# Scratch rows of an expert layer ordered by lane, then by slot tile

## The edit

Lane `p` of slot tile `t` is now row `78 p + t` of both scratch buffers. The three rows that one partition holds of a chunk become one run of 1536 bytes, where they were three rows of 512 bytes, 65,536 bytes apart. The slot numbers from the routing are split on VectorE into lane (`s & 127`) and tile (`s >> 7`) and put together again in the new order, in integers; the zeroing of the buffer is written in the new order too.

```diff
     def scratch(name):
         rows = [nc.dram_tensor(f"{name}{g}", [SLOT_TILES * P, D], F32, kind="Internal").ap() for g in range(GROUPS)]
-        return rows, [r.rearrange("(c u p) d -> p c u d", u=CH, p=P) for r in rows]
+        return rows, [r.rearrange("(p c u) d -> p c u d", u=CH, p=P) for r in rows]
...
+        slot_i = sb("slot_i", [P, GT, TOPK], I32)
+        slot_lane = sb("slot_lane", [P, GT, TOPK], I32)
+        slot_tile = sb("slot_tile", [P, GT, TOPK], I32)
...
             def zero_slots(g):
-                sp.dma_start(xs_rows[g].rearrange("(t p) d -> p t d", p=P),
+                sp.dma_start(xs_rows[g].rearrange("(p t) d -> p t d", p=P),
                              zeros.unsqueeze(1).broadcast_to([P, SLOT_TILES, D])).then_inc(slots_zeroed[g], 16)
...
                     link(dve.tensor_reduce(slot_f[:, a:b, :], hot_slots[:, a:b, :, :], AXX, ALU.add))
-                    dve.tensor_copy(slots[:, first + a:first + b, :], slot_f[:, a:b, :]).then_inc(slots_ready, 1)
+                    link(dve.tensor_copy(slot_i[:, a:b, :], slot_f[:, a:b, :]))
+                    dve.tensor_scalar(slot_lane[:, a:b, :], slot_i[:, a:b, :], P - 1, None, ALU.bitwise_and)
+                    link(dve.tensor_scalar(slot_tile[:, a:b, :], slot_i[:, a:b, :], 7, None,
+                                           ALU.logical_shift_right))
+                    dve.scalar_tensor_tensor(out=slots[:, first + a:first + b, :], in0=slot_lane[:, a:b, :],
+                                             scalar=float(SLOT_TILES), in1=slot_tile[:, a:b, :],
+                                             op0=ALU.mult, op1=ALU.add).then_inc(slots_ready, 1)
```

## What the kernel has to compute

```python
shared = gelu(x @ ws1 + bs1) @ ws2 + bs2
aff = softmax(x @ Wr + br)                 # 31 experts
vals, idx = top_k(aff, 3)                  # three experts for each token
for e in range(31):                        # W1, B1, W2, B2 of expert e; g its gate, 0 where not chosen
    routed += g * (gelu(x @ W1 + B1) @ W2 + B2)
return shared + routed + x

x = x + 0.5 * ffn(layernorm(x))
x = x + attention(layernorm(x))
x = x + 0.5 * ffn(layernorm(x))
```

## Where the time went without the edit

| | |
|---|---|
| time, median of three runs | 695.97 us |
| the profiled execution: its time, its span | 694.37 us, 692.6 us |
| busy: PE, PEld, DVE, ACT, POOL | 488.1, 382.2, 494.4, 246.8, 485.8 us |
| busy in scatters (line 465), in gathers (line 478) | 193.3 us, 189.1 us, 192 instructions each |
| DMA packets, of them under 2 KB | 125871, 117186 |
| DMA queues, share of 16 engines' span | q1 19.7%, q0 13.0%, q10 10.5% |
| chain that ended last, by engine | PE 29%, DVE 27%, POOL 22%, issue 12% |
| mean DMA rate, 161 to 220 us and 560 to 612 us | 220 and 234 GB/s (DMA share 0.80 and 0.84) |

### Profiler output for the unedited kernel

The page is one execution under the profiler, slowest core; times in us unless marked ns, Lnnn a source line. Parts: engine busy times, 40 slices in busy tenths (PEclk is TensorE's granted clock), DMA queues, the critical chain, the costliest instruction groups (busy, mean ns, idle before and its releaser), DMA issues.

```text
span 692.6 us, 11415 instructions
## 1 busy us (share of the span) xinstructions
PE 488.1 (70%) x2877; PEld 382.2 (55%) x2877; DVE 494.4 (71%) x1598; ACT 246.8 (36%) x713; POOL 485.8 (70%) x465
## 2 busy tenths in 40 slices
PE   3938708993997869787767798896289849989100
PEld 3736608882986446454643454566189839977000
DVE  6893816772787598898989979997767627633952
ACT  3314004670665413222421332333056616653000
POOL 3077877777777776664778666687777777777774
PEclk9975867996998798886757978995589969999655
DMA  6998118975996000000120000001189759941332
GB/s 192 304 314 260 42 53 227 271 224 145 248 263 166 7 5 19 23 16 16 46 53 9 0 16 23 24 27 51 52 243 256 229 152 258 266 138 50 96 96 63
DMA packets 125871, 85.61 MB, mean 124 GB/s; under 512 B 10270, under 2 KB 117186, under 8 KB 125826
## 3 DMA queue, kind: packets, MB, share of 16 engines
q1 hardware_dynamic: 71938, 39.45, 19.7%
q0 software_dynamic: 12288, 25.19, 13.0%
q10 hardware_dynamic: 41600, 20.45, 10.5%
HBM read 39.70 MB, written 45.35 MB: 123 GB/s over the span
## 4 chain that ended last, share of the span: by engine, by line
PE 29%; DVE 27%; POOL 22%; issue 12%; DVEq 3%; DMA 3%; ACT 2%; POOLq 0%; ACTq 0%
POOL y_tok L478 13%; POOL xs_rows L465 8%; PE bank L906 6%; PE bank L928 5%; PE bank L893 4%; DVE num_den L1375 3%; DVE hot_slots L1370 3%; PE bank L886 3%; DVEq L1240 2%; PE bank L743 2%; DVE x L1290 2%; DVE xsT L1256 1%; PE bank L970 1%; PE bank L812 1%; DVE top_id L1147 1%
## 5 line engine op out<-in xcount | busy, mean ns | idle before, releaser
L465 POOL DMA_INDIRECT xs_rows<-xn,slots x192 | 193.3, 1007 | 85.4 <-issue 55.7
L478 POOL DMA_INDIRECT y_tok<-ys_rows,slots x192 | 189.1, 985 | 56.8 <-issue 55.6
L645 ACT ACTIVATE hT<-bank,w_ring 128x128 f32<-128x128 f32 x312 | 91.8, 365 | 130.0 <-PE bank L906 126.8
L1250 DVE COPY w_ring<-experts 128x257 f32 x312 | 87.6, 323 | 38.2 <-issue 22.5
L489 POOL TENSOR_TENSOR w_ring<-qk,v_aug 128x1152 f32<-128x1152 f32 x32 | 70.8, 2214 | 54.4 <-ACT qk L564 54.1
L906 PE MATMUL bank<-xsT,w_ring 128*128 128x128 f32 x624 | 93.4, 288 | 8.8 <-DVE xsT L1256 8.7
L1256 DVE COPY xsT<-bank 128x384 f32<-128x384 f32 x104 | 57.2, 550 | 54.8 <-PE bank L886 54.2
L886 PE MATMUL bank<-ident,xs_in 128*128 128x128 f32 x312 | 54.4, 289 | 51.4 <-DMA xs_in<-xs_rows 39.1
L906 PEld LDWEIGHTS bank<-xsT,w_ring 128*128 128x128 f32 x624 | 81.8, 200 | 14.9 <-DVE xsT L1256 14.6
L893 PE MATMUL bank<-w_ring,hT 128*128 128x128 f32 x624 | 87.2, 276 | 1.2 <-ACT hT L645 1.2
L928 PE MATMUL bank<-w_ring,tri 128*128 128x360 f32 (+1 forms) x192 | 81.9, 571 | 3.2 <-POOL w_ring L489 1.8
(11 more groups left out here) (157 smaller groups left out, 763.8 us busy)
## 6 DMA issues: line engine op xcount, KB each, us to landing
xs_in<-xs_rows SPq DMA_DIRECT2D x104, 192.0 KB
ys_rows<-ys_out ACTq DMA_DIRECT2D x104, 192.0 KB
xs_rows<-ys_out SPq DMA_DIRECT2D x2, 4992.0 KB, 26.3
xs_rows<-xn,slots POOLq DMA_INDIRECT x192
y_tok<-ys_rows,slots POOLq DMA_INDIRECT x192, 2.5
out_dram<-x SPq DMA_DIRECT2D x7, 256.0 KB, 2.4
x<-in_L_attn_x_dram SPq DMA_DIRECT2D x2, 512.0 KB, 4.4
out_dram<-x SPq DMA_DIRECT2D x4, 64.0 KB, 1.6
```

The lines of the kernel that those rows point to most:

```text
L465: pool.indirect_dma_start(xs_rows[g], bass.IndirectOffsetOnAxis(slots[:, n, k:k + 1], 0), xn[:, n, :], None).then_inc(xs_scattered[g], 16)
L478: pool.indirect_dma_start(y_tok[:, g * GT + t, k, :], None, ys_rows[g], bass.IndirectOffsetOnAxis(slots[:, g * GT + t, k:k + 1], 0)).then_ ...
L645: ins = act.activation(hT[:, C % 2, u * P:(u + 1) * P], bank[2 + C % 2][:, u * P:(u + 1) * P], ACT.Gelu, bias=w_ring[:, C % RING, u, 2 * F ...
L1250: ins = dve.tensor_copy(w_ring[:, C % RING, u:u + 1, :], experts[:, bass.ds(e, 1), :])
```

## Forecast, written ahead of the run

The prediction took GpSimd's 384 serial indirect transfers and TensorE's expert chunks as bounds. Its terms, -1 (loads) - 2 (indirect relief) + 1 (first and last routing) + 2.5 (third routing), gave about +0.5 on 695.97: 696.5 us, range 690 to 703.

## Measured

The edit hardly moved the run time (+0.34%).

| | before | after |
|---|---|---|
| time, median of 20 runs each on the same chips | 694.44 us (690.63 to 699.05) | 696.88 us (694.21 to 702.07) |
| ratio, after to before, with its 95% interval | | 1.0034 [1.0017, 1.0050] |
| the profiled execution: its time, its span | 694.37, 692.6 us | 694.21, 692.5 us |
| first to last outer product (GpSimd) of the first group | 101.38 us | 98.38 us |
| first to fourth outer product of the second group | 18.55 us | 21.94 us |

A forecast was written before the change was run, and what follows sets the result against it.

The forecast's parts named there:

- GpSimd's pace is set per instruction and doesn't change: GpSimd's 384 indirect transfers: 0.958 us median per scatter, 0.944 per gather, plus about 0.3 us issue; new order takes nothing off.
- The chunk loads get cheaper for the DMA engines, but the loop doesn't wait for them: Chunk transfers: 128 runs of 1536 bytes occupy DMA engines less; TensorE waited only three times, 39.1 us, at group starts.
- A faster load is worth 0.4 us at each start, 1 us in all: Chunk load at group starts: at most part of its 2.61 us saved, perhaps 0.4 us each, 1 us in all.
- Emptier DMA engines give back 2 us of GpSimd's slow transfers: GpSimd's scatters and gathers: slow ones cost 9.4 and 7.9 us; less DMA occupation may return 2 us on the path.
- The arithmetic costs 0.5 us at the first and at the last routing: VectorE slot arithmetic, first part of first and last group: one cast becomes four operations, about 1 us together.
- Three more operations in the third routing add 2 to 3 us, because GpSimd's work holds them up: VectorE in the third routing: the cast already took 3.63 us on the chain; three more small operations may add 2 to 3 us.
- The feared slow side: Scatters and chunk transfers land worse: 144 indirect transfers behind 496 us each 0.2 us longer, 725 us; over 2% slower, chance 0.08.

## Afterwards

### Why the prediction held, and where its sum was off

The prediction was 696.5 us (690 to 703), "within 2%". The measured median is 696.88 us, 0.34% [0.17%, 0.50%] slower than before. The total was met, but the sum behind it had +0.5 us where +2.4 us was measured, and the baseline it stood on, the median of three runs, was 1.5 us above the median of twenty. These two errors nearly cancel, so that the forecast came within 0.4 us is luck.

The main cause of the outcome: the new row order bought nothing that could be measured, and its slot arithmetic cost about 2 us on VectorE. With the chunk transfers in the new order alone, and the old one-cast slots and row addresses, the kernel took 1.0002 times the time of before [0.9971, 1.0033]. With the arithmetic alone, in the old order, it took 1.0027 times [1.0001, 1.0052]. That is most of the whole change's 1.0034, though the two intervals overlap.

Step by step:

- *GpSimd's pace is set per instruction and doesn't change.* Right: 0.958 to 0.960 us for a scatter and 0.944 to 0.947 us for a gather.
- *The chunk loads get cheaper for the DMA engines, but the loop doesn't wait for them.* Right: packets fell from 125,871 to 72,623 and the DMA share of the busiest expert stretches from 0.80 to 0.73 (161 to 220 us) and 0.84 to 0.76 (560 to 612 us). TensorE waited for a load three times, at the starts of rounds, before and after. The page "DMA: Bandwidth & Descriptors" of the Trainium skill gives, in the section "Specifications", 512 bytes as the least transfer for full rate. The trace nearly agrees: the chunk transfers' packets fell to a third, and the share of the queue with the stores (q10) only from 10.5% to 8.8%.
- *A faster load is worth 0.4 us at each start, 1 us in all.* Too large: at the first and the third round the load at the start fell from 2.61 us to 2.41 and 2.42 us, 0.2 us each.
- *Emptier DMA engines give back 2 us of GpSimd's slow transfers.* This is the term that failed most. Scatters and gathers were busy 192.7 and 188.7 us against 193.3 and 189.1, 1.0 us less in all; but with the new order alone it was 193.6 and 189.7 us, 0.9 us more, at the same fall of the DMA share (to 0.73 and 0.76). So the slow transfers didn't get shorter as the DMA engines emptied, and the new order by itself moved the time by 0.1 us [-2.0, 2.3].
- *The arithmetic costs 0.5 us at the first and at the last routing.* Right at the first scatter, which started at 35.8 us instead of 35.3, though at the last scatter of that round nothing of it was left (100.54 us instead of 100.83). Wrong at the last routing, and by a misreading: the scatter at 496.68 us before, taken for the last round's first, is the 143rd of 192 and belongs to the third round. The last round's first began at 499.65 us before and at 500.20 us with the change, when its slots had been ready since 496.5 and 497.0 us.
- *Three more operations in the third routing add 2 to 3 us, because GpSimd's work holds them up.* Right in the trace, a little small. The third routing, the third of the four times that VectorE works out slots, falls into the attention of the second group; there the time from GpSimd's first to its fourth outer product (its large multiplications) rose by 3.4 us (21.94 against 18.55 us), with operations of 0.17 us drawn out to 1.24 and 2.09 us. With the arithmetic taken out of the third routing alone, this stretch was 18.54 us again. That it lies on the path is shown by running the operations there thirteen times: the stretch grew by 13.2 us over before, the time by 12.0 us [9.7, 14.2]. Not all of it seems to reach the end: with the operations run three times the stretch grew by 6.3 us and the time by 3.9 us [2.4, 5.4].

What stays open is the division of those 2.4 us. Without the arithmetic in the third routing the kernel was still 1.0020 times before [0.9994, 1.0047], so the timed runs don't resolve whether all of the price lies there, as the trace suggests, or half of it elsewhere. How long the operations are held also depends on where the routing falls against GpSimd's work: with the new order alone, the one cast took 0.40 us there instead of the 3.63 us of before. The feared slow side, scatters made dearer by rows 39,936 bytes apart, didn't come: GpSimd's transfers kept their pace in the change (0.960 and 0.947 us).

Why moving data took away the holding but not the cost is worth knowing. With the two integer intermediates of the third routing's first part in PSUM instead of SBUF, the four operations took 0.64 us instead of 6.7, and yet the kernel stayed at 1.0021 times before [0.9997, 1.0045]. GpSimd had 10 us of back-to-back work at that moment, and VectorE's next operations within SBUF met it instead.

### What to carry to other kernels

Fewer and longer DMA runs are worth what the waits on those transfers are worth: look for waits in the loop first, and if there are only those at the start of a stage, expect tenths of a microsecond. Before adding even tiny VectorE operations, look at what GpSimd runs at that time: operations of 0.17 us took 1.2 to 3.6 us each behind GpSimd's elementwise work, and freeing four of them passed most of the wait to those behind them (21.94 to 20.79 us for the stretch they lie in). And two profiled executions with equal spans don't show that two kernels are equal: compare stretch by stretch, and repeat the timing.

### What the runs showed of the hardware

VectorE's cast within SBUF was held not just by the GpSimd instruction that was running, but through those that followed it without a gap. In the change without the third routing's arithmetic it began at 363.28 us, while GpSimd issued an indirect transfer, and ended at 366.92, behind an outer product and a product that began only at 363.71 and 365.84. An indirect transfer alone held it less or not at all: with the new order alone the cast began 0.71 us into a gather and ended with it, after 0.40 us, and in the kernel before, at the last routing, it began at 496.28 us, 0.09 us ahead of a scatter's end, and took 0.17 us. With its output in PSUM it began 0.60 us into a gather and took 0.17 us. An operation with one operand in PSUM and one in SBUF took 0.17 us under GpSimd's outer product, where the same with both in SBUF took 2.09 us.

The transfers' shape had an effect on the issuing side too: issuing one chunk load took SyncE's queue 0.333 us instead of 0.373, and one chunk store ScalarE's 0.343 instead of 0.383 us (medians of 104).
